# A region per expert in the table of rows, its places found and its rows scattered block by block

### Which function is being tuned?

```python
messages_fwd  = concat([H[heads], E, H[heads] + E, H[heads] * E]) @ W_fwd.T + b_fwd      # 53125 edges
messages_back = concat([H[tails], E, H[tails] + E, H[tails] * E]) @ W_back.T + b_back
agg = segment_sum(messages, dst, n) / max(cnt, 1)                                       # 3125 nodes, 256 wide
x   = x + layernorm(leaky_relu(agg) + H) * gamma + beta
xf  = layernorm(x)
idx = argmax(xf @ router_w.T + router_b)                                                # one of 32 experts
h   = relu(xf @ W1[idx] + b1[idx])                                                      # 64 wide
x   = x + relu(h @ W2[idx] + b2[idx])
```

### What does the change do?

Each expert gets a region of 27 tiles of rows in the table, and one spare tile follows the last region. In the block loop, a turn after the pick, TensorE counts the block's rows of each expert and adds the sums so far (which begin at the regions' bases), VectorE reads each row's place out of that, and GpSimd, eight blocks behind its own work, scatters the block. The early fill of the whole table is gone; once the counts are known, 16 transfers from SyncE's queue and 16 from ScalarE's write 128 padding rows each at the regions' ends, and one more writes the spare tile. SyncE waits for all of these before it loads the rows, each tile now by a transfer of its own from a row number read from a table. That table, one row per tile, is worked out on 56 partitions and turned by three small products of TensorE.

```diff
+REG = (N // P + 2) * P
+SPARE = NX * REG
-        xs_dram = dram("rows_by_expert", (FT * P, XR))
+        xs_dram = dram("rows_by_expert", (SPARE + P, XR))
+        pad_rows = w_gnn[0:P // 4, 2 * 6 * D - 4 * XR:]
-        DEPTH = 6
+        DEPTH = 7
+        def pad_ends(eng, kind, e0):
+            for e in range(e0, e0 + NX // 2, 8):
+                _, ends = nc.values_load_multi_w_load_instructions(
+                    ends_x[0:1, e:e + 8], engines=[kind], min_val=0, max_val=SPARE - P, ...)
+                for row in ends:
+                    eng.dma_start(xs_dram[bass.ds(row, P), :].rearrange("(p a) w -> p (a w)", a=4),
+                                  pad_rows).then_inc(pads_out, 16)
 # SyncE, after the block loop
+            sp.wait_ge(pad_ready, 2)
+            sp.wait_ge(ends_known, 1)
+            pad_ends(sp, mybir.EngineType.SP, 0)
+            sp.dma_start(xs_dram[SPARE:SPARE + P, :]..., pad_rows).then_inc(pads_out, 16)
             sp.wait_ge(xs_out, 16 * NBLK)
+            sp.wait_ge(pads_out, 16 * (NX + 1))
+            sp.wait_ge(tiles_known, 1)
             def load_rows(k):
+                _, row = nc.values_load_multi_w_load_instructions(tile_row[0:1, k * ES:(k + 1) * ES], ...)
...
-                sp.dma_start(xt2[k % XB], xs_dram[k * ES * P:(k + 1) * ES * P, :].rearrange("(s p) d -> p s d", p=P)
-                             ).then_inc(xt_in[k % XB], 16)
+                for s in range(ES):
+                    sp.dma_start(xt2[k % XB][:, s, :], xs_dram[bass.ds(row[s], P), :]).then_inc(xt_in[k % XB], 16)
 # GpSimd, block loop (unrolled)
+            for i in range(NBLK + 8):
+                if i < NBLK:
...
+                    g.tensor_tensor(xb, xb, be_r, ALU.add).then_inc(xb_ready, 1)
...
+                if i >= 8:
+                    b = i - 8
...
+                    g.wait_ge(place_known, b + 1)
+                    g.indirect_dma_start(out=xs_dram[:, :], out_offset=..., in_=S0[0:n, b, 0:XR], ...).then_inc(xs_out, 16)
 # ScalarE, in the loop over edge tiles; and before the feed-forward loop
-            a.dma_start(xs_dram.rearrange("(p g) w -> p g w", p=P),
-                        pad_row.rearrange("p (g w) -> p g w", g=1).broadcast_to([P, FT, XR])
-                        ).then_inc(xs_init, 16)
+            pad_ends(a, mybir.EngineType.Activation, NX // 2)
 # VectorE, block loop
+                if has(i, 7):
...
+                    v.wait_ge(place_ready, b1_)
+                    v.scalar_tensor_tensor(spoiled, place_ps, 1.0, chosen, ALU.mult, ALU.mult,
+                                           accum_out=slot_x).then_inc(place_sum, 1)
+                    v.tensor_tensor(chosen_sum, chosen_sum, chosen, ALU.add).then_inc(sum_ready, 1)
+                    v.wait_ge(place_sum, b1_)
+                    v.tensor_copy(col(slot_xi, b), slot_x).then_inc(place_known, 1)
                 if has(i, 6):
...
+                        v.tensor_scalar(chosen, iota_f[:, 0:NX], eid, None, ALU.is_equal).then_inc(chosen_ready, 1)
 # VectorE, after the loop: the 800-wide steps L1096 to L1128 are replaced by
+            v.wait_ge(place_ready, NBLK + 1)
+            v.tensor_copy(ends_x, sum_ps[0:1, :]).then_inc(ends_known, 1)
...
 # TensorE, block loop, between products(0, i - 1) and transposes(0, i)
+                if has(i, 6):
+                    pe.wait_ge(chosen_ready, i - 5)
+                    nc.tensor.matmul(place_ps, before[:, :], chosen, start=True, stop=False)
+                    nc.tensor.matmul(place_ps, ones_m[:, :], chosen_sum, start=False, stop=True).then_inc(place_ready, 1)
...
             pe.wait_ge(all_sent, 1)
-            for i in range(6):
+            for i in range(16):
                 nc.tensor.matmul(f_o_ps[i % 3], ident[:, :], w_gnn[:, 0:D], start=True, stop=True)
```

More of the change, by code:

```diff
@@ L183, in gnn_ffn @@
         mi8 = rows[:, 448:456].bitcast(mybir.dt.uint32)
-        eid = rows[:, 460:460 + NBLK]
+        eid = rows[:, 460:461]
+        tile_no = rows[:, 461:462]
+        cols = rows[0:FT, 462:465]
+        cols_i = rows[0:FT, 465:467].bitcast(I32)
+        step_r = rows[:, 96:96 + NX]
         valid = rows[:, 490:491]
-        slot_x = rows[:, 500:500 + NBLK]
-        slot_xi = rows[:, 530:530 + NBLK].bitcast(I32)
+        slot_x = rows[:, 492:493]
+        slot_xi = rows[:, 532:532 + NBLK].bitcast(I32)
         ex = [rows[:, 560 + NX * i:560 + NX * (i + 1)] for i in range(8)]
[L189 to L195, removed]
+        ends_x = rows[0:1, 500:500 + NX].bitcast(I32)
+        tile_row = rows[0:1, 820:820 + FT].bitcast(I32)
+        tile_ei = rows[0:1, 940:940 + 2 * FT].bitcast(I32)
+        chosen, chosen_sum, spoiled = ex[6], ex[7], ex[5]
+        at_least, moved = w_gnn[0:FT, 0:NX], w_gnn[0:FT, NX:2 * NX]
+        pad_rows = w_gnn[0:P // 4, 2 * 6 * D - 4 * XR:]
         xt2 = [arena[:, i * ES * XR:(i + 1) * ES * XR].rearrange("p (s w) -> p s w", s=ES) for i in range(XB)]
@@ L204, in gnn_ffn @@
         b1T = rows[0:NH, 360:360 + NX]
-        pad_row = rows[:, 0:XR]
-        node_id = S0[:, :, XR - 1].bitcast(I32)
+        node_id = S0[:, :, XR - 1:XR].bitcast(I32)
         ps = [ctx.enter_context(nc.psum_tensor(f"ps{i}", [P, 1024], F32)) for i in range(4)]
@@ L222, in gnn_ffn @@
         init_out = sem("init_out")
-        xs_init = sem("xs_init")
         cmp_done = sem("cmp_done")
@@ L259, in gnn_ffn @@
         ffw_in = sem("ffw_in")
-        onehot_ready, ranks_ready = sem("onehot_ready"), sem("ranks_ready")
-        slots_x_ready, xs_out = sem("slots_x_ready"), sem("xs_out")
+        chosen_ready, place_ready = sem("chosen_ready"), sem("place_ready")
+        place_sum, place_known, xs_out = sem("place_sum"), sem("place_known"), sem("xs_out")
+        sum_ready = sem("sum_ready")
+        ends_known, pads_out = sem("ends_known"), sem("pads_out")
         xt_in = [sem(f"xt_in{i}") for i in range(XB)]
@@ L269, in gnn_ffn @@
         out_done = [sem(f"out_done{s}") for s in range(YG)]
+        place_ps = ps[3][:, 512 + 2 * NX:512 + 3 * NX]
+        sum_ps = ps[0][:, 0:NX]
+        col_ps = [ps[1][0:1, i * 64:i * 64 + FT] for i in range(3)]
         f_xT_ps = [banks[i][:, 0:2 * P] for i in range(3)]
@@ L289, in gnn_ffn @@
         block = ctx.enter_context(nc.Block())
+        def pad_ends(eng, kind, e0):
+            for e in range(e0, e0 + NX // 2, 8):
+                _, ends = nc.values_load_multi_w_load_instructions(
+                    ends_x[0:1, e:e + 8], engines=[kind], min_val=0, max_val=SPARE - P,
+                    skip_runtime_bounds_check_because="a region's base and a count of at most N")
+                for row in ends:
+                    eng.dma_start(xs_dram[bass.ds(row, P), :].rearrange("(p a) w -> p (a w)", a=4),
+                                  pad_rows).then_inc(pads_out, 16)
         @block.sync
@@ L375, in _ @@
             sp.wait_ge(loop_done, 1)
-            sp.wait_ge(xs_init, 16)
             for r, v in ((bf_r, b_fwd), (bb_r, b_back), (ga_r, gamma), (be_r, beta), (rb_r, router_b)):
@@ L412, in _ @@
             rows_of(NBLK)
+            sp.wait_ge(pad_ready, 2)
+            sp.wait_ge(ends_known, 1)
+            pad_ends(sp, mybir.EngineType.SP, 0)
+            sp.dma_start(xs_dram[SPARE:SPARE + P, :].rearrange("(p a) w -> p (a w)", a=4),
+                         pad_rows).then_inc(pads_out, 16)
             sp.wait_ge(xs_out, 16 * NBLK)
+            sp.wait_ge(pads_out, 16 * (NX + 1))
+            sp.wait_ge(tiles_known, 1)
             def load_rows(k):
+                _, row = nc.values_load_multi_w_load_instructions(
+                    tile_row[0:1, k * ES:(k + 1) * ES], engines=[mybir.EngineType.SP], min_val=0, max_val=SPARE,
+                    skip_runtime_bounds_check_because="clamped to the spare rows when computed")
                 if k >= XB:
@@ L462, in _ @@
                 g.memset(arena[:, a0:min(a0 + SW, FROM_AT)], 0.0).then_inc(zeroed, 1)
-            g.memset(pad_row[:, 0:XR - 1], 0.0).then_inc(pad_ready, 1)
-            g.memset(pad_row[:, XR - 1:XR].bitcast(I32), 1 << 20).then_inc(pad_ready, 1)
             g.wait_ge(flag_known, 1)
@@ L538, in _ @@
             g.nop().then_inc(xb_ready, 1)
[L539 to L554, removed]
+            for i in range(NBLK + 8):
+                if i < NBLK:
+                    xb = arena[:, i * SW + 2 * D:i * SW + 3 * D]
+                    g.wait_ge(hx_in, 32 * (i + 1))
+                    g.tensor_tensor(xb, xb, be_r, ALU.add).then_inc(xb_ready, 1)
+                if i == NBLK + 1:
+                    g.wait_ge(agg_ready, NBLK)
+                    g.memset(pad_rows, 0.0).then_inc(pad_ready, 1)
+                    g.wait_ge(pad_ready, 1)
+                    g.memset(pad_rows.bitcast(I32).rearrange("p (a w) -> p a w", a=4)[:, :, XR - 1], 1 << 20
+                             ).then_inc(pad_ready, 1)
+                if i >= 8:
+                    b = i - 8
+                    n = P if b < NBLK - 1 else TAIL
+                    g.wait_ge(block_done, b + 1)
```

(78 more changed lines are left out.)

### Where does the old version spend its time?

One profiled execution on the slowest core, in us unless ns is written; L12 is line 12 of the kernel. 1 busy time (PEld: TensorE's weight loads), 2 busy tenths in 40 slices (PEclk: granted clock), 3 DMA queues, 4 the chain that ended last, 5 costly groups with the idle time before them and its releaser, 6 DMA issues.

```text
span 2159.1 us, 38749 instructions
## 1 busy us (share of the span) xinstructions
PE 1642.6 (76%) x5309; PEld 973.3 (45%) x5309; DVE 1492.6 (69%) x3299; ACT 1201.1 (56%) x3458; POOL 1383.8 (64%) x1447
## 2 busy tenths in 40 slices
PE   5567646676666666766667899999999998998267
PEld 2233323233332333333323455555555556997167
DVE  7456536565565665656556899999999995777456
ACT  5657646665656656556565655555555554554034
POOL 3477757777777777777777577777777772010356
PEclk6689888888888898888898999999999999999579
DMA  6655596555555555555555576777776774115143
GB/s 203 211 157 150 158 215 174 158 150 153 155 154 156 149 156 155 152 156 152 153 153 153 156 204 199 203 203 200 202 200 203 205 196 77 35 48 91 41 132 87
DMA packets 294860, 337.41 MB, mean 156 GB/s; under 512 B 112888, under 2 KB 249228, under 8 KB 294187
## 3 DMA queue, kind: packets, MB, share of 16 engines
q0 software_dynamic: 66288, 176.71, 27.5%
q1 hardware_dynamic: 220322, 147.59, 25.9%
q10 hardware_dynamic: 8214, 12.72, 2.3%
HBM read 257.06 MB, written 84.04 MB: 158 GB/s over the span
## 4 chain that ended last, share of the span: by engine, by line
PE 36%; issue 22%; POOL 21%; DMA 11%; DVE 4%; ACT 3%; SPq 2%; POOLq 1%; DVEq 0%; ACTq 0%
PE ps L1261 17%; POOL X L493 11%; PE ps L1262 8%; POOL rows_by_src L502 8%; PE ps L1291 5%; DMA rows_by_src<-X,slot_to 4%; DMA X<-to_table 3%; DMA X<-h_rows,X 2%; PE ps L1284 1%; PE ps L1353 1%; PE ps L1364 1%; POOL rows_by_expert L552 1%; PE ps L1372 1%; DMA X<-rows_by_src 1%; ACT X L575 1%
## 5 line engine op out<-in xcount | busy, mean ns | idle before, releaser
L1261 PE MATMUL ps<-X,PROH 128*128 128x512 f32 x1760 | 1016.3, 661 | 409.6 <-DVE PROH L956 407.8
L493 POOL DMA_INDIRECT X<-h_rows,X x880 | 845.9, 961 | 350.9 <-issue 218.5
L971 DVE TENSOR_TENSOR arena<-arena,ps 128x769 f32 x880 | 835.2, 949 | 19.9 <-PE ps L1262 18.1
L613 ACT ACTIVATE PROH<-dist,ones_m 128x128 f32<-128x128 f32 x880 | 353.4, 402 | 548.2 <-PE ps L1262 514.4
L956 DVE TENSOR_TENSOR PROH<-X 128x256 f32<-128x256 f32 x880 | 378.1, 430 | 395.0 <-DMA X<-h_rows,X 273.5
L1261 PEld LDWEIGHTS ps<-X,PROH 128*128 128x128 f32 x1760 | 343.8, 208 | 551.6 <-DVE PROH L956 507.0
L1262 PEld LDWEIGHTS ps<-PROH 128*128 128x128 f32 x1760 | 360.4, 205 | 474.8 <-issue 474.8
L1262 PE MATMUL ps<-PROH 128*128 128x257 f32 x1760 | 562.2, 403 | 0.0
L502 POOL DMA_INDIRECT rows_by_src<-X,slot_to x416 | 421.4, 1013 | 131.2 <-issue 124.8
L610 ACT ACTIVATE dist<-iota_f,key_blk 128x128 f32<-128x128 f32 x440 | 176.7, 401 | 14.3
L610 ACT ACTIVATE dist<-iota_f,X 128x128 f32<-128x128 f32 x440 | 170.7, 388 | 2.2 <-DMA X<-rows_by_src 2.2
(11 more groups left out here) (218 smaller groups left out, 948.4 us busy)
## 6 DMA issues: line engine op xcount, KB each, us to landing
X<-rows_by_src SPq DMA_DIRECT2D x440, 129.0 KB
X<-in_edge_attr_dram SPq DMA_DIRECT2D x440, 128.0 KB
X<-h_rows,X POOLq DMA_INDIRECT x880
rows_by_expert<-rows ACTq DMA_DIRECT2D x1, 7252.0 KB, 57.1
arena<-rows_by_expert SPq DMA_DIRECT2D x14, 518.0 KB, 3.9
X<-to_table SPq DMA_DIRECT2D x440, 3.0 KB
rows_by_src<-X,slot_to POOLq DMA_INDIRECT x416, 2.6
rows_by_src<-w_gnn SPq DMA_DIRECT2D x1, 3225.0 KB, 25.1
```

The source lines that it names most:

```text
L493: g.indirect_dma_start(out=Xv[:, u, at_:at_ + D], out_offset=None, in_=table_rows[:, :], in_offset=bass.IndirectOffsetOnAxis(ap=Xi[:, u, 2 ...
L613: a.activation(OHv[:, u % RING, :], dist[:, (u % 2) * P:(u % 2 + 1) * P], ACT.Relu, scale=-1.0, bias=ones_m[:, 0:1]).then_inc(oh_ready, 1)
L971: v.tensor_tensor(sums, sums, ps[u % RING][:, 0:SW], ALU.add).then_inc(summed, 1)
L1261: nc.tensor.matmul(acc[:, 0:512], OHv[:, u % RING, :], Xv[:, u, 0:2 * D], start=True, stop=True)
```

### What were the times without the change?

| what | us |
|---|---|
| median of 3 runs (2154.85 to 2159.9) | 2155.22 |
| profiled execution, its time / its span | 2160.92 / 2159.1 |
| the table's padding, 7252.0 KB, issued at 277.3, to landing | 57.1 |
| block loop, first staging to the last pick of an expert (L1020) | about 1820 to 2007.8 |
| places, all blocks at once (L1096 to L1128) | 2007.83 to 2026.98 |
| 25 scatters (L552), one every 1.28 | 2027.88 to 2061.13 |
| first loaded row used (L1160) / end of the span | 2069.39 / 2159.1 |

### What did the forecast say?

The prediction took GpSimd's gathers to pace the edge loop, VectorE the block loop, and a serial stretch to follow. It summed 2155 - 35 (stretch) - 16 (early fill) + 21 (block loop) to about 2125 us, range 2106 to 2143.

### Faster or slower?

The changed kernel takes 2243.29 us (median of 4 runs, 2240.32 to 2244.83) against 2155.52 us before: the ratio is 1.04, with a 95% interval of 1.0383 to 1.0417. The forecast was 2125 us. The profiled execution has a span of 2242.0 us.

What follows compares the result with a forecast made beforehand.

Steps and rivals of the forecast that it cites:

- The early fill of the table with padding: Edge loop: while in flight it cost GpSimd 14 gathers, 18 us; removing it was counted as 16 us saved.
- The serial stretch between the block loop and the feed-forward loop: Between these loops: 61.5 us of serial counting, scattering and loading becomes about 26 us, saving 35 us.
- VectorE's new steps and the longer drain: Block loop: four small steps add about 1.0 us to each of 18 full turns, 3 us to the drain: 21 us.
- the padding: Before the feed-forward loop: 33 transfers, 4.4 MB, at 220 to 320 GB/s take 14 to 20 us, put at 17.
- TensorE's counting hides behind VectorE: Block loop: TensorE's four small passes per turn hide behind VectorE's added steps, with no time of their own in the sum.
- a closed loop between the two engines: Block loop: VectorE's steps and TensorE's pick wait lengthen a turn by 2 us or more; about 2170 us, chance of slower 0.05.

### Why was the prediction wrong?

**What the change saves was forecast right in kind.** The three terms of the sum can be read from the changed kernel with TensorE's counting moved to the end of its turn, which took 2129.65 us where 2125 us had been forecast for the change. The early fill of the table with padding was to cost the edge loop 16 us; put back into that kernel, it made it 13.9 us longer (2143.59 us). The serial stretch between the block loop and the feed-forward loop was to shrink by 35 us; in the changed kernel it shrank from 61.6 to 32.4 us, so by 29.2, and with the counting moved it was as short (32.5). VectorE's new steps and the longer drain were to cost the block loop 21 us; with the wait out of the way the block loop grew from 202.8 to 217.9 us, so by 15.1, and a turn (from VectorE's first step on a block's products to the same step for the next block) from 7.2 to 7.9 us where 8.2 was forecast. That the total came within 5 us of the forecast is in part luck: the savings were put some 8 us too large and the price of VectorE's steps 6 us too large, which nearly cancel.

**The term that was mis-sized on the good side is the padding.** Its 33 transfers were put at 17 us, from 220 to 320 GB/s. They took 24.0 us, from the first issue at 2123.89 to the landing of the last at 2147.94. The windows of the changed kernel, core-wide, show why for 16 of these 24 us (busy time and count of TensorE, its weight loads, VectorE, ScalarE and GpSimd, then TensorE's granted clock, DMA share and GB/s):

```profile
2128.00:2132.00 4.00, 2.35 (x6) 1.91 (x7) 0.89 (x3) 0.00 (x0) 0.00 (x0) 0.50 0.97 208
2132.00:2136.00 4.00, 4.00 (x16) 3.36 (x15) 0.00 (x0) 0.00 (x0) 0.00 (x0) 0.75 0.92 195
2136.00:2140.00 4.00, 2.95 (x14) 2.27 (x12) 0.00 (x0) 0.00 (x0) 0.00 (x0) 1.00 0.94 196
2140.00:2144.00 4.00, 0.00 (x0) 0.00 (x0) 0.00 (x0) 0.00 (x0) 0.00 (x0) 1.00 0.97 200
```

The DMA engines were 92 to 97% busy at 195 to 208 GB/s, so in this time the transfers were bounded by the DMA engines, not by the two queues that issued them.

**The step that failed is that TensorE's counting hides behind VectorE.** The prediction had a turn of the block loop grow by VectorE's own new steps, about 1.0 us, and put the counting on TensorE and its wait at nothing. It named a closed loop between the two engines as the way to a loss, at 2 us or more a turn and about 2170 us with slow padding, but held it for unlikely, since the pick (VectorE's choice of each row's expert) would be done long before TensorE asks for it. TensorE asks for it in the middle of its turn, right after the first half of a block's products, and at that time VectorE still has more than half of its 7.90 us ahead of it: TensorE stood 4.22 us there. And TensorE had no time to spare: in a stretch of the kernel before (1858 to 1865 us) it was busy for 7.00 of 7.00 us. Behind that wait, in TensorE's program order, are the first transposes and the second half of the products, which have nothing to do with the pick; but VectorE cannot pass the reading of these products (L1073) without them. So the two parts of a turn that ran side by side came one after the other: VectorE's 7.90 us up to the last step of the pick (its one-hot form), then 5.83 us of TensorE, 13.73 us in all, 6.5 us more than before. On TensorE's side these 6.5 us are the 4.22 us of standing, 1.75 us by a lower clock (shown below) and about 0.5 us of counting.

**This wait is the main cause of the slowdown, shown from both sides.** With the wait and the counting products moved to the end of TensorE's turn, behind the router's products (the logits), and every other piece of the change kept, the kernel took 2129.65 us, 113.6 us less than the changed kernel's 2243.29. With that wait alone added to the kernel before, without counting, new steps or scatters in the loop, it took 2276.96 us, 121.0 us more than the 2155.97 of the kernel before beside it. In the changed kernel the block loop lost 131.9 us, and the gains elsewhere (19.7 and 29.2 us in the two profiles, the first of them with some 4 us of scatter between profiles) gave back 48.9: 83.0 us, against 82.9 us between the two spans.

**The lower clock is part of the price.** The granted clock, in TensorE's part of one turn of the changed kernel and then of the kernel before with that wait alone (same columns as above):

```profile
1943.70:1946.30 2.60, 2.60 (x9) 2.08 (x8) 0.00 (x0) 1.57 (x4) 0.00 (x0) 0.51 0.00 0
1946.30:1947.90 1.60, 1.60 (x10) 1.40 (x9) 0.00 (x0) 0.00 (x0) 0.00 (x0) 1.00 0.00 0
```

```profile
1937.60:1939.20 1.60, 1.54 (x7) 1.54 (x8) 0.01 (x1) 0.00 (x0) 0.00 (x0) 0.50 0.00 0
1939.20:1943.90 4.70, 4.70 (x15) 3.71 (x14) 0.00 (x0) 1.57 (x4) 0.00 (x0) 0.56 0.00 0
```

After standing for 4.22 us in the one and 3.52 us in the other, TensorE is granted about half its speed, 1.2 GHz, for most of the products that VectorE then waits for. In the kernel before (1858 to 1872 us) and with the wait moved (1873 to 1889 us), where it does not stand for long, the clock shows 1.00. The twelve passes of the second products took 4.00 us in the changed kernel and 2.76 us with the wait moved; the transposes ahead of them took 1.33 and 0.82 us. Together that is 1.75 of the 6.5 us by which a turn grew, so the clock is about a quarter of the price, and it follows from the wait. The Trainium skill, page "TensorE: Matmul & The Clock Gate", section "What's actually happening", says that the lower rate is the resting state and that activity releases it. The trace agrees: behind the wait the clock shows 0.51, and with TensorE at work again it is back at 1.00.

**What a closer reading would have shown.** The price could have been read before: the order of TensorE's turn was in the diff, and the timeline before had the pick at the end of VectorE's turn, directly ahead of its reading of the products (L1025), and the second products directly ahead of that reading on TensorE's side. An estimate from these rows: VectorE's 7.2 us and then TensorE's 3.4 us from the first transposes (1860.62) to the end of the second products (1864.03) are 10.6 us a turn, even at the full clock and without new steps; over 18 turns that is some 61 us more, above the 51 us that were to be saved. The kernel before also has TensorE wait for this very pick already, but ahead of the logits at the end of its turn, where in the steady turns it did not stand at all. The Trainium skill, page "PSUM — Partial Sum Buffer", section "Engine vs sequencer instructions", says that matmuls start and complete in program order. The trace agrees: in the turns of the changed kernel the second products (L1314) start only behind the counting (L1325).

### What carries over to other kernels?

In a software pipeline over engines, a new wait costs not what it waits for but everything behind it in that engine's program order that another engine needs in the same turn. So draw the cycle: if engine A's wait is for the end of B's turn, and B's next turn begins with something that A does after the wait, the turn becomes the sum of the two parts and no longer their maximum. Here five turns of distance between a block's products and its counting did not help, because the pick was made in the same turn that counted it; at the end of TensorE's turn, behind all that VectorE needs next, the same wait left VectorE no idle time in the steady turns.

### What was not expected of the hardware?

Transfers of 129.5 KB from 32 partitions to a table in memory, two queues at once, filled the DMA engines to 92 to 97% at about 200 GB/s. Once the engines were full, issuing one such transfer took about 1.14 us (median of the 16 on SyncE's queue), against 0.31 us for the shortest. With nothing added to the kernel before but a wait on which TensorE stands 3.5 us in every turn, its clock fell to 0.50 and 0.56 in the 6.3 us that followed, so that this bare wait made a turn (13.66 us) almost as long as that of the changed kernel (13.73), which has the new work in it as well.
